# The edge stage of the graph transformer: destination rows held, and running sums built, by scans over turned tiles instead of row additions

## The chip, the cores and the metric

One NeuronCore of a Trainium2 chip. The metric is the device time of one launch in microseconds (us): the median of the runs shown.

## The reference, cut to what matters

Four graph layers follow each other over the same graph: 6250 nodes of 128 features and 100,000 edges, sorted by destination node. The third layer, the one that the change touches, is a graph transformer with 8 heads of 16 features:

```python
q, k, v = x @ Wq + bq, x @ Wk + bk, x @ Wv + bv        # (n, 8, 16) each
scores = sum(q[src] * k[dst], -1) / sqrt(16) + edge_attr @ We + be
ex = exp(scores - segment_max(scores, dst)[dst])
den = segment_sum(ex, dst)
agg = segment_sum(v[src] * (ex / den[dst])[..., None], dst)
```

For each edge the source's q and v and the destination's k are needed, and all sums run over the edges of one destination, which are neighbours because of the sorting.

## The kernel before, in words

The 100,352 (padded) edges are laid out as 128 partitions x 784 columns, each partition holding a run of consecutive edges. An edge stage goes over them in NG = 56 turns of B = 14 columns. Four of the kernel's stages work on edges in this way with gathers: stage 0 (first layer), stage 2 (the transformer), stages 3 and 4 (the two attention layers). Stage 1 ranks and sorts the edges by source (a scatter of 14 columns a turn) and then runs a sorted pass with no gather. Between the edge stages lie node stages that make tables.

In a turn g of stage 2:

- POOL waits for free rows (`rows_used`) and for the indices of the group (`idx_staged`), then issues 14 indirect gathers (L708), one per column; each brings 128 rows of 264 values (q and v) into one of two halves of `rows`. The queue runs ahead by up to two groups.
- SP loads the spread destination rows of a group (k, written only at the first edge of each destination, zeros elsewhere) from HBM into one of two halves of `dstf` (L581), after `dst_used` says that an older group was held.
- DVE waits for the gathered rows (`rows_landed`), multiplies them with the held destination rows (`held` in PSUM), reduces to scores (L1283), adds the edge bias, takes the running maximum forwards and backwards with two short scans (L2086, L2087) and writes the differences `df` (`scores_ready`). ACT takes the exponential (L1211). DVE weights the last state and the 14 value rows (two products through the helper at L1269); the second one frees the gathered rows.
- DVE then runs a loop of 28 dependent steps (`turn`, through the helper at L1280): for each column j one running sum `S3[j] = S3[j-1] * same_chain[j] + message[j]` (128 x 136) and one held row of the next group `held[j] = held[j-1] * same_chain[j] + dstf[j]` (128 x 128). `same_chain` is 1 if the edge has the destination of its predecessor and 0 otherwise. Each step waits for a semaphore of the step two before it; sums and holds alternate.
- ACT copies maxima, stages the indices of the group two ahead (L1223) and, when the sums are done, stores the 14 states to HBM from its own queue (L1232).

The attention stages 3 and 4 have no rows to hold. They keep their messages turned, feature by feature with 15 columns each in PSUM, so that one scan (L2050) along the columns builds all running sums at once; a gate of zeros and ones (`chain_gate`, written by ACT at L1188) cuts the sums where the destination or the feature changes. ACT turns the result back into rows (L1226).

The order of work is written out by hand; every engine's queue is in program order.

Of the kernel before, what the change touches and what calls it, by code (L numbers as in the profile page):

```python
# [64 lines left out]
def build(nc, a, out):  # L65
    with ExitStack() as ctx:
# [3 lines left out]
        def sem(name):  # L70
            return ctx.enter_context(nc.semaphore(name))
# [185 lines left out]
        chain_exq = psA[:, 2048:2048 + 4 * (B + 1)]  # L257
        held = psA[:, 2048:2048 + B * D].rearrange("p (b d) -> p b d", d=D)
# [41 lines left out]
        gates_ready = sem("gates_ready")  # L300
        states_turned = sem("states_turned")
# [646 lines left out]
        def _(act):  # L948
# [91 lines left out]
            for ph in range(6):  # L1040
# [149 lines left out]

                if ph >= 3:
                    act.wait_ge(n_stage, KG * (ph + 1))
                    act.wait_ge(n_kept, 3 * KG)
                    chain_gates(0)
                for it in range(IT if ph != 1 else 0):
                    for s in range(2):
                        g = it * 2 + s
                        act.wait_ge(scores_ready, g + (1 + ph * NG))
# [10 lines left out]
                        else:  # L1209
                            n = H * (B + 1)  # L1210
                            act.activation((chain_exq if ph >= 3 else exq)[:, 0:n], df[:, 0:n], ACT.Exp).then_inc(weights_ready, 1)  # L1211
# [13 lines left out]
                        if ph >= 3:  # L1225
                            act.activation(S3[:, :, 0:F], chain_msg.rearrange("p (f b) -> p b f", b=B + 1)[:, 1:B + 1, :], ACT.Copy).then_inc(states_turned, 1)  # L1226
                            if g < NG - 1:
                                chain_gates(g + 1)
                            act.wait_ge(states_turned, g + 1 + (ph - 3) * NG)
# [18 lines left out]
        def _(dve):  # L1248
# [19 lines left out]
            def tt(o_, a_, b_, op):  # L1268
                return dve.tensor_tensor(o_, a_, b_, op)  # L1269
# [489 lines left out]
            for ph in range(6):  # L1759
# [236 lines left out]
                if ph != 1:  # L1996
# [6 lines left out]
                    link(dve.memset(held[:, B - 1, :], 0.0)) if ZW[ph] == ROW else None  # L2003
# [8 lines left out]
                parts = Steps(msg_ready)  # L2012
                wide = int(ZW[ph] == ROW)
# [24 lines left out]
                def turned_messages(g, G3, Sp):  # L2038
# [4 lines left out]
                    if g:  # L2043
                        dve.wait_ge(states_turned, g + (ph - 3) * NG)  # L2044
# [5 lines left out]
                    tell(dve.tensor_tensor_scan(chain_msg, chain_gate, chain_msg, 0.0, ALU.mult, ALU.add), su)  # L2050

                def turn(it, last):
                    for s in range(2):
# [19 lines left out]
                        else:  # L2073

                            s3 = hb(sc)[:, :, 1:B + 1]
                            if ph == 2:
                                link(tt(G3[:, :, 0:D], G3[:, :, 0:D], held, ALU.mult))
                                link(red(s3.rearrange("p h b -> p b h"), h4(G3[:, :, 0:D], 8)))
                                link(stt(s3, s3, 0.25, e3[:, :, ce], ALU.mult, ALU.add))
# [10 lines left out]
                            if ph >= 3:  # L2090
                                turned_messages(g, G3, Sp)
                                continue
                            dve.wait_ge(sums_saved[s], it * 16 + (16 + 16 * IT * TURN[ph]))
                            dve.wait_ge(weights_ready, g + (1 + NG * ph))
                            e3x = hb(exq)[:, :, 1:B + 1]
                            note(tt(fixr[:, 0:F].rearrange("p (h d) -> p h d", h=H), Sp[:, 0:F].rearrange("p (h d) -> p h d", h=H),
                                    hb(exq)[:, :, 0].unsqueeze(2).to_broadcast([P, H, d1]), ALU.mult))
                            tell(tt(msgp[:, 0:B * F].rearrange("p (b h d) -> p b h d", b=B, h=H), h4(G3[:, :, V:V + F], H),
                                    e3x.rearrange("p h b -> p b h").unsqueeze(3).to_broadcast([P, B, H, d1]), ALU.mult), ru)
                            dve.wait_ge(dve_step, st.value())  # L2100
# [34 lines left out]
                if ph != 1:  # L2135
# [3 lines left out]
                    if wide:  # L2139
# [22 lines left out]
                if ph >= 3:  # L2162
                    dve.wait_ge(states_turned, (ph - 2) * NG)
# [65 lines left out]
```

## Time and profile before

| | |
|---|---|
| median of 3 runs | 6681.19 us (6679.62 to 6683.69) |
| profiled execution, span | 7599.6 us, 37104 instructions; the page gives no time of its own around the span |
| DVE busy | 4666.3 us (61%) |
| POOL busy | 4386.9 us (58%) |
| PE busy | 1283.1 us (17%) |
| ACT busy | 1410.9 us (19%) |
| DMA | 136 GB/s mean |

The span is that of one profiled execution, which is longer here than the unprofiled runs. Busy time counts each instruction from its start to its end, and instructions of one engine may overlap. In the slices of the page, stage 0 lies at about 260 to 1440 us, the ranking at 1440 to 2950, the sorted pass at 2950 to 3400, the transformer's edge stage at 3600 to 4840, the attention stages at 5160 to 6260 and 6400 to 7500.

### The profile page before, as it was taken

How to read it: one execution, taken by the hardware profiler on the slowest of the kernel's cores; microseconds unless marked ns; L12 is line 12 of the kernel's file. 1: busy time of each engine (PE TensorE's matmuls, PEld its weight loads, DVE VectorE, ACT ScalarE, POOL GpSimd, SP SyncE). 2: the span in 40 equal slices, each digit the busy share in tenths (PEclk: the TensorE clock that was granted, in tenths of full speed). 3: DMA queues.
4: the chain of work that ended last, by engine and by line, in shares of the span. 5: the costliest groups of instructions: out<-in, count | busy, mean ns of one | idle time of the engine just before them, and what ended most of it. 6: DMA issues, size and time to landing. Idle time of an engine off the chain costs nothing. (4 is left out here: it accounts for less than half of the span.)

```text
span 7599.6 us, 37104 instructions
## 1 busy us (share of the span) xinstructions
PE 1283.1 (17%) x8049; PEld 1112.1 (15%) x8049; DVE 4666.3 (61%) x9328; ACT 1410.9 (19%) x3648; POOL 4386.9 (58%) x4445
## 2 busy tenths in 40 slices
PE   7100000143443333333000000370000001000000
PEld 6100000033343333332000000250000001000000
DVE  7677777687676667996677777544443434433435
ACT  0122212220000002442000000262222211222223
POOL 1666566545565554005666666426777767777775
PEclk9555555555555555556555555585555555555555
DMA  9555445323333224773555555203333332333332
GB/s 347 179 181 185 164 161 171 120 85 103 101 109 103 95 98 157 296 268 91 176 179 174 180 179 181 85 20 93 106 99 101 101 90 66 111 102 101 97 100 80
DMA packets 338944, 1032.97 MB, mean 136 GB/s; under 512 B 100325, under 2 KB 163137, under 8 KB 331294
## 3 DMA queue, kind: packets, MB, share of 16 engines
q0 software_dynamic: 166752, 401.68, 18.9%
q1 hardware_dynamic: 116642, 342.34, 12.9%
q10 hardware_dynamic: 55324, 286.57, 10.1%
q8 instruction: 63, 1.03, 0.1%
q14 instruction: 163, 1.34, 0.1%
HBM read 602.97 MB, written 427.39 MB: 136 GB/s over the span
## 5 line engine op out<-in xcount | busy, mean ns | idle before, releaser
L708 POOL DMA_INDIRECT rows<-table,idx x3136 | 3091.7, 986 | 1446.0 <-issue 1022.3
L635 POOL DMA_INDIRECT by_src<-ebuf,place x784 | 767.8, 979 | 561.4 <-DVE place L1277 295.9
L1280 DVE SCALAR_TENSOR_TENSOR psA<-psA,cont,dstf 128x128 f32<-128x128 f32 (+1 forms) x2349 | 838.0, 357 | 291.2 <-remote 205.9
L1269 DVE TENSOR_TENSOR sc<-rows,ebuf 128x56 f32<-128x56 f32 x112 | 28.2, 252 | 1196.5 <-DMA rows<-table,idx 1196.5
L1280 DVE SCALAR_TENSOR_TENSOR sums<-sums,cont,psA 128x128 f32<-128x128 f32 (+1 forms) x1512 | 521.2, 345 | 225.0 <-remote 139.9
L934 PE MATMUL psA<-dstf,ones 128*128 128x512 f32 x10 | 9.9, 1113 | 3446.9 <-DVE dstf L2169 3446.9
L803 PE MATMUL psA<-attr,sums 128*128 128x49 f32 x1568 | 406.0, 403 | 747.4 <-DVE attr L1458 735.3
L803 PEld LDWEIGHTS psA<-attr,sums 128*128 128x128 f32 x1568 | 397.0, 326 | 761.1 <-DVE attr L1458 748.7
L934 PEld LDWEIGHTS psA<-dstf,ones 128*128 128x128 f32 x10 | 2.7, 318 | 3448.6 <-issue 3448.6
L2050 DVE TENSOR_TENSOR_SCAN psA<-rows,psA 128x1980 f32<-128x1980 f32 x112 | 480.0, 4286 | 3.9
L1211 ACT ACTIVATE psA<-df 128x60 f32<-128x60 f32 (+1 forms) x168 | 40.4, 241 | 2104.9 <-DVE df L1269 1120.4
L1269 DVE TENSOR_TENSOR psA<-rows,psA 128x1848 f32<-128x1848 f32 (+1 forms) x168 | 352.8, 2100 | 0.2
L1269 DVE TENSOR_TENSOR rows<-psA,rows 128x1792 f32<-128x1792 f32 (+2 forms) x168 | 200.1, 1192 | 213.6 <-remote 159.2
L654 POOL DMA_INDIRECT spread_wide<-rows,nidx x147 | 152.0, 1034 | 305.5 <-DVE rows L1269 220.7
L999 ACT ACTIVATE ebuf<-psA 128x1792 f32<-128x1792 f32 x56 | 93.6, 1672 | 1193.2 <-DVE psA L1280 1059.7
L715 POOL DMA_INDIRECT fixr<-states,fixi x5 | 4.7, 945 | 524.0 <-DMA states<-sums 467.3
L646 POOL DMA_INDIRECT sums<-states,nidx x245 | 251.4, 1026 | 81.0 <-issue 72.8
L1226 ACT ACTIVATE sums<-psA 128x1848 f32<-128x1848 f32 x112 | 191.5, 1710 | 459.8 <-DVE psA L2050 275.1
L1269 DVE TENSOR_TENSOR rows<-rows,psA 128x1792 bf16<-128x1792 bf16 (+3 forms) x121 | 234.4, 1937 | 52.1 <-remote 30.3
L775 PE MATMUL psA<-ebuf 128*128 128x49 bf16 x504 | 54.5, 276 | 1151.8 <-DVE ebuf L1269 989.2
L1205 ACT ACTIVATE psA<-rows,wt 128x128 f32<-128x128 f32 x784 | 232.9, 352 | 33.5 <-issue 18.8
L654 POOL DMA_INDIRECT spread_slim<-dstf,nidx x98 | 99.9, 1020 | 220.7 <-DVE aux L1280 193.3
(332 smaller groups left out, 5548.4 us busy)
## 6 DMA issues: line engine op xcount, KB each, us to landing
dstf<-spread_wide SPq DMA_DIRECT2D x168, 924.0 KB
states<-sums ACTq DMA_DIRECT2D x150, 952.0 KB, 3.7
rows<-by_src SPq DMA_DIRECT2D x55, 1035.0 KB, 5.1
states<-sums ACTq DMA_DIRECT2D x56, 1008.0 KB
spread_wide<-sums SPq DMA_DIRECT2D x56, 924.0 KB, 24.3
states<-sums ACTq DMA_DIRECT2D x56, 903.0 KB
rows<-table,idx POOLq DMA_INDIRECT x3136
msg<-low_rows SPq DMA_DIRECT2D x56, 448.0 KB
```

The source lines that it names most:

```text
L635: pool.indirect_dma_start(by_src[:, :], bass.IndirectOffsetOnAxis(ap=place[:, s, j:j + 1], axis=0), payload[:, s, j, :], None).then_inc(so ...
L646: pool.indirect_dma_start(nrows[g % NS][:, b * w:(b + 1) * w], None, states[ph - 1][:, :], bass.IndirectOffsetOnAxis(ap=nidx[:, order, k:k ...
L654: pool.indirect_dma_start(spread[ph][:, :], bass.IndirectOffsetOnAxis(ap=nidx[:, 1, k:k + 1], axis=0), zslot(ph, g)[:, b * ZW[ph]:(b + 1) ...
L708: pool.indirect_dma_start(rows[:, at:at + GW[ph]], None, table[ph][:, :], bass.IndirectOffsetOnAxis(ap=idx[:, s, j:j + 1], axis=0)).then_i ...
L775: m = pe.matmul(cells, hotS[:, :, j], hotSH[:, :, j], start=False, stop=True, skip_group_check=True)
L803: pe.matmul(t, hotT[s][:, j, :], cell[:, :, j], start=True, stop=False)
L999: act.activation(payload[:, s, :, 0:ROW].rearrange("p b (h d) -> p b h d", d=33)[:, :, :, 0:32], heldS[:, :, 0:D].rearrange("p b (h d) -> ...
L1205: m = act.activation(gated[:, j * D:(j + 1) * D], rows[:, at:at + D], ACT.Copy, scale=wt[:, s, j:j + 1])
L1226: act.activation(S3[:, :, 0:F], chain_msg.rearrange("p (f b) -> p b f", b=B + 1)[:, 1:B + 1, :], ACT.Copy).then_inc(states_turned, 1)
L1269: return dve.tensor_tensor(o_, a_, b_, op)
L1280: return dve.scalar_tensor_tensor(o_, a_, s_, b_, op0, op1)
L2050: tell(dve.tensor_tensor_scan(chain_msg, chain_gate, chain_msg, 0.0, ALU.mult, ALU.add), su)
```

## The change

In stage 2 both chains of row additions go. PSUM holds two turned tiles: `wide_held` (128 features x 15 columns) and `wide_msg` (136 x 15). ACT, ahead of each exponential, copies the last held column to the front, writes the 14 destination rows of the next group turned into `wide_held` and writes a gate of 64 x 14 values in bf16; after the sums it writes the states back as rows and a second gate of 68 x 14 values. DVE holds the rows of the next group by two scans of 64 x 15 elements each, placed between the differences and the weighting, writes the weighted messages turned, and sums them by two scans of 68 x 15 elements. The product with the held rows reads them turned and tells ACT by a new semaphore. The exponentials move from PSUM to SBUF. Stages 3 and 4 count `states_turned` from a value higher by 56.

The diff, without the declarations of the four new semaphores and most of the unchanged lines:

```diff
@@ -255,6 +255,11 @@
...
         chain_exq = psA[:, 2048:2048 + 4 * (B + 1)]
+        wide_msg = psA[:, 0:(B + 1) * 136]
+        wide_held = psA[:, 2048:2048 + (B + 1) * D]
+        wide_exq = sflat[:, 0:8 * (B + 1)]
+        acc_gate = msg[:, 0:(B + 1) * 34].bitcast(BF16)
+        hold_gate = msg[:, (B + 1) * 34:(B + 1) * 66].bitcast(BF16)
         held = psA[:, 2048:2048 + B * D].rearrange("p (b d) -> p b d", d=D)
@@ -1188,13 +1197,39 @@
...
+                def wide_gates_of(gate, feats, g):
+                    return act.activation(gate.rearrange("p (f b) -> p f b", b=B + 1)[:, :, 1:B + 1],
+                                          cont[:, g * B:(g + 1) * B].unsqueeze(1).to_broadcast([P, feats, B]), ACT.Copy)
+                def turn_held(g):
+                    view = wide_held.rearrange("p (f b) -> p f b", b=B + 1)
+                    act.wait_ge(dst_landed[g % 2], 16 + 32 * IT + 16 * (g // 2))
+                    if g:
+                        act.wait_ge(mixed2, g)
+                        act.activation(view[:, :, 0], view[:, :, B], ACT.Copy).then_inc(carried2, 1)
+                        act.wait_ge(carried2, g)
+                        act.activation(view[:, :, 1:B + 1].rearrange("p f b -> p b f"), dstf[:, g % 2, :, 0:D], ACT.Copy)
+                    else:
+                        act.wait_ge(zfirst_in, 48)
+                        act.activation(view[:, :, 0:2], zrow[:, 0:D].unsqueeze(2).to_broadcast([P, D, 2]), ACT.Copy)
+                        act.activation(view[:, :, 2:B + 1].rearrange("p f b -> p b f"), dstf[:, 0, 1:B, 0:D], ACT.Copy)
+                    wide_gates_of(hold_gate, 64, g).then_inc(turned2, 1)
                 if ph >= 3:
...
                     chain_gates(0)
+                if ph == 2:
+                    act.wait_ge(n_stage, KG * 3)
+                    turn_held(0)
+                    wide_gates_of(acc_gate, 68, 0).then_inc(wide_gates, 1)
                 for it in range(IT if ph != 1 else 0):
...
                         g = it * 2 + s
+                        if ph == 2 and g < NG - 1:
+                            turn_held(g + 1)
                         act.wait_ge(scores_ready, g + (1 + ph * NG))
@@ -1208,7 +1243,7 @@
...
                             n = H * (B + 1)
-                            act.activation((chain_exq if ph >= 3 else exq)[:, 0:n], df[:, 0:n], ACT.Exp).then_inc(weights_ready, 1)
+                            act.activation((chain_exq if ph >= 3 else wide_exq)[:, 0:n], df[:, 0:n], ACT.Exp).then_inc(weights_ready, 1)
                             act.wait_ge(sums_saved[s], it * 16 + (16 + 16 * IT * TURN[ph]))
@@ -1226,7 +1261,12 @@
...
                                 chain_gates(g + 1)
-                            act.wait_ge(states_turned, g + 1 + (ph - 3) * NG)
+                            act.wait_ge(states_turned, g + 1 + (ph - 2) * NG)
+                        if ph == 2:
+                            act.activation(S3[:, :, 0:F], wide_msg.rearrange("p (f b) -> p b f", b=B + 1)[:, 1:B + 1, :], ACT.Copy).then_inc(states_turned, 1)
+                            if g < NG - 1:
+                                wide_gates_of(acc_gate, 68, g + 1).then_inc(wide_gates, 1)
+                            act.wait_ge(states_turned, g + 1)
                         if ph:
@@ -2000,7 +2040,10 @@
...
                         link(dve.memset(chain_gate.rearrange("p (f b) -> p f b", b=B + 1)[:, :, 0], 0.0))
-                    link(dve.memset(held[:, B - 1, :], 0.0)) if ZW[ph] == ROW else None
+                    if ph == 2:
+                        for gate in (acc_gate, hold_gate):
+                            link(dve.memset(gate.rearrange("p (f b) -> p f b", b=B + 1)[:, :, 0], 0.0))
+                    link(dve.memset(held[:, B - 1, :], 0.0)) if ph == 0 else None
                     link(cp(w2p, bias[:, bb("L0_gnn_W2"), :])) if ph == 0 else None
@@ -2010,6 +2053,7 @@
...
                 parts = Steps(msg_ready)
+                mxd = Steps(mixed2)
                 wide = int(ZW[ph] == ROW)
@@ -2041,13 +2085,37 @@
...
                     if g:
-                        dve.wait_ge(states_turned, g + (ph - 3) * NG)
+                        dve.wait_ge(states_turned, g + (ph - 2) * NG)
                     note(tt(by_feature[:, :, :, 0], Sp[:, 0:F].rearrange("p (h d) -> p h d", h=H), eq[:, :, 0].unsqueeze(2).to_broadcast([P, H, d1]), ALU.mult))
...
                     tell(dve.tensor_tensor_scan(chain_msg, chain_gate, chain_msg, 0.0, ALU.mult, ALU.add), su)
+                def hold_turn(g):
+                    dve.wait_ge(turned2, g + 1)
+                    dve.tensor_tensor_scan(wide_held[:, 0:64 * (B + 1)], hold_gate, wide_held[:, 0:64 * (B + 1)], 0.0, ALU.mult, ALU.add)
+                    dve.tensor_tensor_scan(wide_held[:, 64 * (B + 1):D * (B + 1)], hold_gate, wide_held[:, 64 * (B + 1):D * (B + 1)],
+                                           0.0, ALU.mult, ALU.add).then_inc(dst_used, 1)
+                    du.add()
+                def wide_messages(g, G3, Sp):
+                    eq = hb(wide_exq)
+                    by_feature = wide_msg.rearrange("p (h d b) -> p h d b", h=H, b=B + 1)
+                    dve.wait_ge(weights_ready, g + (1 + NG * ph))
+                    if g:
+                        dve.wait_ge(states_turned, g)
+                    note(tt(by_feature[:, :, :, 0], Sp[:, 0:F].rearrange("p (h d) -> p h d", h=H), eq[:, :, 0].unsqueeze(2).to_broadcast([P, H, d1]), ALU.mult))
+                    tell(tt(by_feature[:, :, :, 1:B + 1].rearrange("p h d b -> p b h d"), h4(G3[:, :, V:V + F], H),
+                            eq[:, :, 1:B + 1].rearrange("p h b -> p b h").unsqueeze(3).to_broadcast([P, B, H, d1]), ALU.mult), ru)
+                    dve.wait_ge(dve_step, st.value())
+                    dve.wait_ge(wide_gates, g + 1)
+                    half = 68 * (B + 1)
+                    dve.tensor_tensor_scan(wide_msg[:, 0:half], acc_gate, wide_msg[:, 0:half], 0.0, ALU.mult, ALU.add)
+                    tell(dve.tensor_tensor_scan(wide_msg[:, half:2 * half], acc_gate, wide_msg[:, half:2 * half], 0.0, ALU.mult, ALU.add), su)
@@ -2074,7 +2142,9 @@
...
                             if ph == 2:
-                                link(tt(G3[:, :, 0:D], G3[:, :, 0:D], held, ALU.mult))
+                                dve.wait_ge(dst_used, du.value())
+                                tell(tt(G3[:, :, 0:D], G3[:, :, 0:D],
+                                        wide_held.rearrange("p (f b) -> p b f", b=B + 1)[:, 1:B + 1, :], ALU.mult), mxd)
                                 link(red(s3.rearrange("p h b -> p b h"), h4(G3[:, :, 0:D], 8)))
@@ -2090,14 +2160,10 @@
...
                                 continue
-                            dve.wait_ge(sums_saved[s], it * 16 + (16 + 16 * IT * TURN[ph]))
-                            dve.wait_ge(weights_ready, g + (1 + NG * ph))
-                            e3x = hb(exq)[:, :, 1:B + 1]
-                            note(tt(fixr[:, 0:F].rearrange("p (h d) -> p h d", h=H), Sp[:, 0:F].rearrange("p (h d) -> p h d", h=H),
-                                    hb(exq)[:, :, 0].unsqueeze(2).to_broadcast([P, H, d1]), ALU.mult))
-                            tell(tt(msgp[:, 0:B * F].rearrange("p (b h d) -> p b h d", b=B, h=H), h4(G3[:, :, V:V + F], H),
-                                    e3x.rearrange("p h b -> p b h").unsqueeze(3).to_broadcast([P, B, H, d1]), ALU.mult), ru)
-                            dve.wait_ge(dve_step, st.value())
+                            if ahead:
+                                hold_turn(g + 1)
+                            wide_messages(g, G3, Sp)
+                            continue
@@ -2136,7 +2202,9 @@
...
                         link(ts(hb(nf)[:, :, 1:B + 1], same_chain(0).unsqueeze(1).to_broadcast([P, H, B]), -1.0, ALU.add, BIG, ALU.mult))
-                    if wide:
+                    if ph == 2:
+                        hold_turn(0)
+                    if ph == 0:
                         dve.wait_ge(dst_landed[0], 16 + 16 * IT * ph)
@@ -2159,8 +2227,7 @@
...
                     continue
-                if ph >= 3:
-                    dve.wait_ge(states_turned, (ph - 2) * NG)
+                dve.wait_ge(states_turned, (ph - 1) * NG) if ph > 1 else None
                 if ph > 1:
```

## Rows read from the trace of the kernel before

**Rows 1.** The page's first line: the profiled span.

```profile
span 7599.6 us, 37104 instructions
```

**Rows 2.** Busy time by stretch, transformer stage: length, engines' busy us, clock, DMA.

```profile
3626.00:4818.00 1192.00, 0.00 (x0) 0.00 (x0) 866.43 (x1979) 54.60 (x275) 726.80 (x769) 0.50 0.54 176
```

**Rows 3.** Timeline, a quiet transformer turn: start us, us, engine, line, instruction.

```profile
4222.48 2.02 DVE L1269 TENSOR_TENSOR rows<-rows,psA 128x1792 f32<-128x1792 f32 x1
...
4227.82 0.28 DVE L1269 TENSOR_TENSOR df<-sc,mx 128x120 f32<-128x120 f32 x1
...
4228.55 0.30 DVE L1269 TENSOR_TENSOR fixr<-sums,psA 128x136 f32<-128x136 f32 x1 [0.44 <-ACT psA L1211]
...
4230.93 0.21 ACT L1223 ACTIVATE idx<-src 128x14 int32<-128x14 int32 x1 [2.01 <-issue]
4230.93 0.35 DVE L1280 SCALAR_TENSOR_TENSOR sums<-fixr,cont,psA 128x136 f32<-128x136 f32 x1
...
4238.47 2.02 DVE L1269 TENSOR_TENSOR rows<-rows,psA 128x1792 f32<-128x1792 f32 x1
```

**Rows 4.** Timeline: the first batch of gathers, first and last product (56).

```profile
3607.18 0.96 POOL L708 DMA_INDIRECT rows<-table,idx  x1 [0.31 <-issue]
...
3623.45 0.95 POOL L708 DMA_INDIRECT rows<-table,idx  x1 [0.30 <-issue]
...
3626.29 2.02 DVE L1269 TENSOR_TENSOR rows<-rows,psA 128x1792 f32<-128x1792 f32 x1 [9.24 <-DMA rows<-table,idx]
...
4818.44 2.02 DVE L1269 TENSOR_TENSOR rows<-rows,psA 128x1792 f32<-128x1792 f32 x1
```

**Rows 5.** Timeline, two steps of a slow transformer turn.

```profile
3665.32 0.36 DVE L1280 SCALAR_TENSOR_TENSOR psA<-psA,cont,dstf 128x128 f32<-128x128 f32 x1 [1.05 <-remote]
3666.72 0.35 DVE L1280 SCALAR_TENSOR_TENSOR sums<-sums,cont,psA 128x136 f32<-128x136 f32 x1 [1.04 <-remote]
```

**Rows 6.** Timeline, first attention stage: scans (56 in all) and gathers beside them.

```profile
5193.78 4.29 DVE L2050 TENSOR_TENSOR_SCAN psA<-rows,psA 128x1980 f32<-128x1980 f32 x1
...
5263.66 4.29 DVE L2050 TENSOR_TENSOR_SCAN psA<-rows,psA 128x1980 f32<-128x1980 f32 x1
5264.48 0.94 POOL L708 DMA_INDIRECT rows<-table,idx  x1 [0.30 <-issue]
...
5281.50 4.29 DVE L2050 TENSOR_TENSOR_SCAN psA<-rows,psA 128x1980 f32<-128x1980 f32 x1
...
5697.26 4.29 DVE L2050 TENSOR_TENSOR_SCAN psA<-rows,psA 128x1980 f32<-128x1980 f32 x1
...
5716.84 4.29 DVE L2050 TENSOR_TENSOR_SCAN psA<-rows,psA 128x1980 f32<-128x1980 f32 x1
5718.17 1.93 POOL L708 DMA_INDIRECT rows<-table,idx  x1 [0.82 <-issue]
...
6246.09 4.29 DVE L2050 TENSOR_TENSOR_SCAN psA<-rows,psA 128x1980 f32<-128x1980 f32 x1
```

**Rows 7.** Timeline, stage 0: its first and last product of a turn (56).

```profile
264.67 2.03 DVE L1269 TENSOR_TENSOR rows<-psA,rows 128x1792 f32<-128x1792 f32 x1 [8.82 <-DMA rows<-table,idx]
...
1438.95 2.02 DVE L1269 TENSOR_TENSOR rows<-psA,rows 128x1792 f32<-128x1792 f32 x1
```

**Rows 8.** Waits in the ranking (1600 to 2980 us): waiter, what for, us in total, times, longest.

```profile
DVE psA L1277 <- remote: 190.7, 12, 19.7
DVE rows L1269 <- remote: 121.8, 28, 9.6
```

**Rows 9.** Groups by form: instruction, count, busy us, mean ns, idle before.

```profile
L2050 DVE TENSOR_TENSOR_SCAN psA<-rows,psA 128x1980 f32<-128x1980 f32 x112 | 480.0, 4286 | 3.9
...
L1458 DVE TENSOR_TENSOR_SCAN attr<-ebuf,psA 128x784 f32<-128x784 f32 x56 | 100.0, 1786 | 1.9
...
L1188 ACT ACTIVATE rows<-cont 128x1848 f32<-128x1848 f32 x112 | 194.4, 1736 | 8.3 <-DVE aux L1280 8.3
L1226 ACT ACTIVATE sums<-psA 128x1848 f32<-128x1848 f32 x112 | 191.5, 1710 | 459.8 <-DVE psA L2050 275.1 <-issue 184.7
```

More of the change, by code:

```diff
@@ L300, in build @@
         gates_ready = sem("gates_ready")
+        turned2 = sem("turned2")
+        mixed2 = sem("mixed2")
+        wide_gates = sem("wide_gates")
+        carried2 = sem("carried2")
         states_turned = sem("states_turned")
```

## The prediction, made before the change was run

> **What bounds the kernel now.** I read the page first, then the stretch of the transformer edge stage, then single turns of it in the timeline, then the same in the other edge stages. A turn is one group of 14 columns of edges; each edge stage has 56.
>
> The profiled span is 7599.6 us [rows 1], the median of the runs shown is 6681.19 us: the profiled execution is 918 us (13.7%) longer than an ordinary one. The page gives no time around the span, so its own time is taken as the span. Before any term is summed it must be clear which part of the stage exists in an ordinary run.
>
> Over the stage's 1192 us DVE is busy 866 us and POOL 727 us [rows 2], neither full. A quiet turn shows why. From one product of rows and held rows to the next it takes 4238.47 - 4222.48 = 15.99 us, all of it DVE's [rows 3]: 5.62 us to the differences of scores (4222.48 to 4228.10), 0.45 us for ACT's exponential, 2.38 us for the two weighting products (4228.55 to 4230.93), then 7.54 us for 28 row additions, 0.27 us from start to start. But first to last product start make (4818.44 - 3626.29)/55 = 21.68 us a turn [rows 4]. The rest is turns such as the one in [rows 5]: each addition starts 1.40 us after the last and the trace puts the wait down to "remote", nothing that the program does. About every third turn is like it.
>
> POOL meanwhile issues 14 gathers a turn. Thirteen intervals take 3623.45 - 3607.18 = 16.27 us [rows 4], so 1.25 us each and **17.5 us for 14**. DVE starts on a batch 1.9 us after its last gather has ended (3624.40 to 3626.29). If the stalls fall away, POOL's 17.5 us bound the turn and DVE's 16.0 us lie under them.
>
> Do they fall away? The attention stages after this one are bound by gathers alone. In the first one two early scans start 17.84 us apart, two late ones 19.58, and the mean over all is (6246.09 - 5193.78)/55 = 19.13 us [rows 6]; the second is the same loop over as many turns. Against 17.5 that is 1.63 x 110 = 179 us of slowing that comes only once a stage has run for a while. The transformer stage has (21.68 - 17.5) x 55 = 230 us too much, the first edge stage (1438.95 - 264.67)/55 = 21.35, so 212 us [rows 7]. The ranking stage has 190.7 + 121.8 = 312 us of waits on "remote" [rows 8]. Together 933 us, against 918 that an ordinary execution lacks. So I take the slow turns for an effect of profiling, and 17.5 us a turn for the ordinary one. Two checks of that reading. Were the stalls real and the gathers 1.25 us, only the 179 us would explain the 918. Were the gathers 1.14 us outside the profile (16.0 us a turn), the same sum gives 3.13 x 110 + 312 + (21.68 + 21.35 - 32.0) x 55 = 1263 us, 345 too many.
>
> **The change, part by part, for one turn.**
>
> *Removed from DVE*: 14 holds and 14 sums, 7.54 us by their starts [rows 3]. Their durations are 0.35 us each, 9.8 us in all; the 15.99 us between products count, so starts decide. [...] Summed by durations the old turn would seem to be 18.3 us and the change a gain of 45 us, which I therefore don't claim.
>
> *Added to DVE*: two held scans of 64 x 15 = 960 elements and two sum scans of 68 x 15 = 1020. No row has these sizes; 784 elements take 1.786 us and 1980 take 4.286 us [rows 9], so 2.09 ns an element plus 0.147: 2.154 and 2.279 us, together 8.87 us. The gates are bf16 here, f32 in those rows. Bounds: half of it (4.4 us) if bf16 sped a scan up, 20% more (10.6) if strided or mixed operands cost; I take the line through the rows, since two of three operands stay f32 in PSUM.
>
> *Moved*: the held scans of the next turn stand between the differences and the weights, so the 0.45 us for the exponential is covered. DVE's turn: 5.62 + 0.04 + 4.31 + 0.04 + 2.38 + 4.56 + 0.04 = **16.99 us**, 1.0 more than 15.99, and 0.5 under POOL's 17.5. The cover for it is POOL; if gathers took 1.14 us it would cost 1.0 x 56 = 56 us.
>
> *ACT*: per turn one carry copy of 128 elements, a copy of 1792 into PSUM with the order turned, 896 and 952 gates, and the states out (1904). The nearest rows give 1.71 us for 1848 turned elements out of PSUM and 1.74 for 1848 gates [rows 9], so about 0.3 + 1.67 + 0.9 + 0.95 + 1.76 = 5.6 us a turn, less than a third of it. A turned write into PSUM is unmeasured: 1.6 us at the one end, twice that at the other; I take 1.7. Order matters more. ACT gets the sums of the last turn when DVE ends it, works on states and gates until 2.2 us into the new turn, passes the wait for the product (2.06 us), and has carry, rows and held gates done at 5.1 us. Behind these waits on ACT stand the exponential, the copies of maxima, the next indices and the store of states; DVE needs the first at 5.62 and the held rows at 5.66. Margin 0.5 us, so the cost is nothing; without that cover DVE waits.
>
> *Waits moved with it*: rows are freed for POOL once the weighting is done, now at 5.62 + 4.35 + 2.38 = 12.4 us instead of 8.45, plus 0.21 us for the indices [rows 3]. POOL starts the next batch but one at 17.5 - 1.9 + 0.3 = 15.9 us. The margin falls from 7.2 to 3.3 us and holds. SP's load of destination rows waits for the held scan, which ends 10.0 us into a turn; the rows are needed at 2 us two turns on, 27 us later, as much as now. SP and POOL get no instruction more or less. The store of states on ACT's queue leaves 1.8 us later a turn and has two turns' time.
>
> *Once*: two small memsets under the first gathers: nothing. The last turn has no holds: 5.62 + 0.45 + 2.38 + 4.56 + 1.76 = 14.8 us to the store of states. The last one of before takes 5.62 + 0.45 + 2.38 and 14 sums that follow on themselves, 0.35 us [rows 3] and 0.04 between, 5.5: 13.9. Plus 1 us.
>
> **Sum**: 56 x 0 + 1 = +1 us: 6681.19 + 1 = **6682 us**. On the profiled execution it is different: the steps at which it stalls are gone, and a gather-bound turn of the attention stages' kind (19.1) would take 2.5 x 56 = 140 us off its span. A shorter span is no shorter run.
>
> **Rivals.**
> *The stalls are real* (faster). For it: they stand in the trace, and the 28 chained steps are what the change removes. Against: the account of 918 us. The turn falls from 21.68 to 17.5: -234 us, 6447; if an eighth of it is real, -30 us, 6650. Chance 0.17.
> *DVE bounds the turn already* (slower). Gathers faster than 1.20 us outside the profile, the point below which more than 0.2% shows; at 1.14 or less the full 56 us, 6737; halfway 6709. For it: the 0.30 us between gathers are unexplained, and a profile that slows DVE could slow them. Against: the same account. Chance 0.17.
> *ACT comes late* (slower). If the turned copy takes 3.4 us, held rows are ready at 6.8 us, DVE's turn is 18.1, 0.6 over POOL: 0.6 x 56 = 34 us, 6715. The point from which it decides is 1.0 us of lateness. Chance 0.10.
> *The scans slow the gathers* (slower). In late attention turns a gather in the scan takes 1.93 us and the turn 19.6. With 2.1 x 56 = 118 us: 6799. Against: in the early turns a gather inside the scan takes 0.94 us [rows 6]. The Trainium skill (SBUF - State Buffer, Who interferes with whom) says that DVE holds a port pair against GpSimd for a whole instruction in a 2-port mode, and not with at most one SBUF input, which is the case of these scans; by that rule the trace's early turns are the right ones. Chance 0.04.
>
> **How the numbers follow.** No change 0.52. About 0.2%, 13 us, is what a measurement of this kernel can tell from nothing. Faster by more: 0.17. Slower: 0.17 + 0.10 + 0.04 = 0.31. Same: 0.52. The range runs from 6650 (an eighth of the stalls real) to 6745 (DVE-bound in full, and 8 us for a scan dearer than the line); it leaves out most of the first rival and the last one, about 0.19.
>
> **What would show it.** In the profile of the changed kernel: scans at 2.15 and 2.28 us; quiet turns of 17.0 to 17.5 us with DVE waiting for gathered rows; held rows' gates on ACT done before the differences; gathers still 1.25 us apart; turns of 30 us and more gone or rarer; a span shorter by some 140 us, a median unchanged. The prediction is wrong if the median falls with the span (stalls real), or if it rises by 14 to 60 us with DVE never waiting for rows (DVE-bound) or waiting for ACT's held rows.

## The result

The changed kernel takes 6750.39 us (median of 4 runs, 6729.41 to 6752.16) against 6682.44 us of the kernel before on the same chip (4 runs): ratio 1.0097, 95% interval 1.0085 to 1.0109. It is 1% **slower**, 68 us, where no change was forecast, and lies above the range.

The profiled execution of the changed kernel took 6729.41 us, 1.7 us more than its span, so this profile, unlike that of before [rows 1], shows an ordinary execution. It is the shortest of the four, though: the stretch from the transformer's last product to the first scan of the attention stages takes 346.0 us in it and 361.9 us in the second profile of the kernel before (experiment 1). In the sixteen traces without slow turns this stretch takes 346 to 365 us, whatever the kernel, and no run here says why; so whole spans of single executions are not to be compared, turns of the stage are. (In all rows DVE is VectorE, ACT is ScalarE, and POOL is GpSimd, which issues the gathers.) The page's first line, its busy times, its slices for DVE and POOL, and its group of the row gathers of all stages:

```profile
span 6727.7 us, 36151 instructions
...
PE 1273.1 (19%) x8049; PEld 1105.7 (16%) x8049; DVE 4687.9 (70%) x7985; ACT 1716.8 (26%) x3928; POOL 4347.2 (65%) x4445
...
DVE  8688888799999969976888887444444443444445
...
POOL 0677777657777750036777776347777767777775
...
L717 POOL DMA_INDIRECT rows<-table,idx x3136 | 3045.7, 971 | 983.1 <-issue 974.2
```

The groups by form of the transformer stage (columns as in [rows 9]) have the new instructions: four scans a turn at 2.14 to 2.29 us and the weighting product, now `psA<-rows,small`, which is the point to keep in mind:

```profile
L2117 DVE TENSOR_TENSOR_SCAN psA<-msg,psA 128x1020 f32<-128x1020 bf16 x56 | 128.0, 2286 | 1.9
L2118 DVE TENSOR_TENSOR_SCAN psA<-msg,psA 128x1020 f32<-128x1020 bf16 x56 | 126.6, 2260 | 0.0
L2099 DVE TENSOR_TENSOR_SCAN psA<-msg,psA 128x960 f32<-128x960 bf16 x56 | 121.0, 2161 | 18.2 <-ACT msg L1202 16.3
L1309 DVE TENSOR_TENSOR psA<-rows,small 128x1904 f32<-128x1904 f32 x56 | 120.0, 2143 | 0.0
```

The timeline of one turn of the changed kernel answers to [rows 3], with POOL's gathers around the weighting product. Before it stand the first and after it the last product of the 56 turns:

```profile
3131.63 2.02 DVE L1309 TENSOR_TENSOR rows<-rows,psA 128x1792 f32<-128x1792 f32 x1 [7.51 <-DMA rows<-table,idx]
...
3300.41 2.02 DVE L1309 TENSOR_TENSOR rows<-rows,psA 128x1792 f32<-128x1792 f32 x1 [3.26 <-issue]
...
3302.52 0.26 ACT L1211 ACTIVATE psA<-psA 128x128 f32<-128x128 f32 x1 [2.70 <-DVE rows L1309]
3302.81 1.67 ACT L1213 ACTIVATE psA<-dstf 128x1792 f32<-128x1792 f32 x1
...
3304.42 0.93 ACT L1202 ACTIVATE msg<-cont 128x896 bf16<-128x896 f32 x1
...
3305.71 0.28 DVE L1309 TENSOR_TENSOR df<-sc,mx 128x120 f32<-128x120 f32 x1
3306.03 0.30 ACT L1246 ACTIVATE small<-df 128x120 f32<-128x120 f32 x1 [0.68 <-DVE df L1309]
3306.03 2.16 DVE L2099 TENSOR_TENSOR_SCAN psA<-msg,psA 128x960 f32<-128x960 bf16 x1
...
3308.10 2.13 DVE L2100 TENSOR_TENSOR_SCAN psA<-msg,psA 128x960 f32<-128x960 bf16 x1
...
3310.05 0.94 POOL L717 DMA_INDIRECT rows<-table,idx  x1 [0.30 <-issue]
...
3310.33 2.14 DVE L1309 TENSOR_TENSOR psA<-rows,small 128x1904 f32<-128x1904 f32 x1
3311.29 1.99 POOL L717 DMA_INDIRECT rows<-table,idx  x1 [0.30 <-issue]
...
3312.51 2.29 DVE L2117 TENSOR_TENSOR_SCAN psA<-msg,psA 128x1020 f32<-128x1020 bf16 x1
3313.59 0.95 POOL L717 DMA_INDIRECT rows<-table,idx  x1 [0.30 <-issue]
3314.71 2.26 DVE L2118 TENSOR_TENSOR_SCAN psA<-msg,psA 128x1020 f32<-128x1020 bf16 x1
...
3317.00 1.76 ACT L1266 ACTIVATE sums<-psA 128x1904 f32<-128x1904 f32 x1 [4.28 <-DVE psA L2118]
...
3319.01 2.02 DVE L1309 TENSOR_TENSOR rows<-rows,psA 128x1792 f32<-128x1792 f32 x1 [2.05 <-issue]
...
4161.20 2.02 DVE L1309 TENSOR_TENSOR rows<-rows,psA 128x1792 f32<-128x1792 f32 x1 [1.98 <-issue]
```

The turn is 3319.01 - 3300.41 = 18.60 us; over the stage it is (4161.20 - 3131.63)/55 = 18.72 us. DVE works 16.6 of them and then stands 2.0 us; the row names no releaser, but its last instruction ended long before. So the turn is set by gathered rows, as forecast, and not at 17.5 us but at 18.6. What is new is the one gather of 1.99 us. It starts 0.96 us into the weighting product and ends at 3313.28, 0.81 us after the product has ended (3312.47). The gather of 3310.05 started before the product and took 0.94 us. So it goes in every turn but the last, which has no gather beside it: 55 gathers start inside the product, 0.59 to 1.20 us into it, all 55 are long (1.75 to 2.37 us) and end 0.81 us after it. The longest of the stage's other gathers takes 1.07 us. In this turn the loss is 1.99 - 0.94 = 1.05 us.

A theory follows. The change moved the exponentials from PSUM to SBUF (`small`), to the weighting product both inputs now come from SBUF, and POOL's gather beside it is held until it ends (the expectations call this the theory 'port'). The rivals were that ACT's write, the tensor they lie in, the new scans or the later freeing of rows does it, and that the slow turns of [rows 5] were real after all.

### The profile page after: what moved, and what is told of

It is laid out like the page before. It is cut to its first block and busy times, and to the rows that moved or that the text cites. A ratio compares the mean times of both kernels' runs of the same rounds, so it can differ in the third digit from the quotient of the medians.

```text
span 6727.7 us, 36151 instructions
## 1 busy us (share of the span) xinstructions
PE 1273.1 (19%) x8049; PEld 1105.7 (16%) x8049; DVE 4687.9 (70%) x7985; ACT 1716.8 (26%) x3928; POOL 4347.2 (65%) x4445
## 3 DMA queue, kind: packets, MB, share of 16 engines
q8 instruction: 63, 1.03, 0.1%
## 5 line engine op out<-in xcount | busy, mean ns | idle before, releaser
L717 POOL DMA_INDIRECT rows<-table,idx x3136 | 3045.7, 971 | 983.1 <-issue 974.2
L1320 DVE SCALAR_TENSOR_TENSOR psA<-psA,cont,dstf 128x128 f32<-128x128 f32 (+1 forms) x1566 | 560.2, 358 | 51.9 <-ACT ebuf L1010 31.7
L1320 DVE SCALAR_TENSOR_TENSOR sums<-sums,cont,psA 128x128 f32<-128x128 f32 x784 | 267.1, 341 | 30.0 <-ACT psA L1240 29.1
L1246 ACT ACTIVATE psA<-df 128x60 f32<-128x60 f32 x112 | 25.1, 224 | 867.1 <-DVE df L1309 867.1
L1309 DVE TENSOR_TENSOR psA<-rows,psA 128x1848 f32<-128x1848 f32 x112 | 233.0, 2080 | 0.1
```

The lines of the kernel that those rows point to most:

```text
L717: pool.indirect_dma_start(rows[:, at:at + GW[ph]], None, table[ph][:, :], bass.IndirectOffsetOnAxis(ap=idx[:, s, j:j + 1], axis=0)).then_i ...
L1320: return dve.scalar_tensor_tensor(o_, a_, s_, b_, op0, op1)
```

## The experiments

All kernels were compared with the kernel before on the same chip. "Turn" is the mean over the 56 turns, first to last product of rows and held rows divided by 55.

**1. The kernel before, profiled once more**, nothing edited.

> The kernel before, unchanged, for a second profile. If the slow turns of the first profile were an effect of profiling, a span near 6680 us has turns of 17.5 us in the transformer stage, bound by 14 gathers of 1.25 us, with no gather over 1.2 us there and DVE waiting some 1.5 us a turn for rows. If DVE bounded the turn in ordinary runs, it shows 16.0 us a turn and gathers that wait for free rows.

It took 6688.8 us with a span of 6687.1, 912.5 us under [rows 1] for the same program. Its waits show none on "remote" from the ranking to the end of the transformer stage, and the stage's 784 gathers take 1.12 us at most. The group of all row gathers, first and last product of the stage, and between them a weighting product with one input in PSUM and the gather that starts 0.89 us into it, not held:

```profile
L708 POOL DMA_INDIRECT rows<-table,idx x3136 | 2985.0, 952 | 987.1 <-issue 976.5
...
3134.29 2.02 DVE L1269 TENSOR_TENSOR rows<-rows,psA 128x1792 f32<-128x1792 f32 x1 [9.27 <-DMA rows<-table,idx]
...
3304.18 2.14 DVE L1269 TENSOR_TENSOR psA<-rows,psA 128x1904 f32<-128x1904 f32 x1
3305.07 0.94 POOL L708 DMA_INDIRECT rows<-table,idx  x1 [0.30 <-issue]
...
4104.99 2.02 DVE L1269 TENSOR_TENSOR rows<-rows,psA 128x1792 f32<-128x1792 f32 x1
```

The turn is 17.65 us, and both attention stages run at 17.56. The slow turns were an effect of the first profile. This is the profile that the changed kernel is to be laid beside: 18.72 - 17.65 = 1.07, times 55 = 59 us of the 68. The gathers' own busy time says the same: 3045.7 - 2985.0 = 60.7 us more for as many gathers.

The 17.65 us are a mean. Most turns take 17.1 to 17.9 us, but one in nine takes 20.5 to 23.7 because its rows land late, and the three behind it take 16.0 or little more, as their rows are already there. POOL issues evenly meanwhile (1.26 us from gather to gather over the stage), so the mean is still POOL's. Why those rows land late is open.

**2. The changed kernel with the exponentials in PSUM.** The second held scan is made to wait for ACT's write, which now goes into the columns of `psA` right behind `wide_held`.

```
-        wide_exq = sflat[:, 0:8 * (B + 1)]
+        wide_exq = psA[:, 3968:3968 + 8 * (B + 1)]
...
+                    if g:
+                        dve.wait_ge(weights_ready, g + NG * ph)
```

> The kernel after with the exponentials put back into PSUM (and DVE's wait for them moved between the two held scans). Theory 'port': in the kernel after the weighting product reads two SBUF operands, rows and exponentials, and the gather that POOL starts beside it ends only 0.8 us after the product; with the exponentials in PSUM no gather is over 1.2 us, the turn falls from 18.7 to 17.5 us, and the time by 56 x 1.2 = 67 us to about 6685, no different from before. Rival 'rows freed late' (POOL waits because the weighting is 4 us later in the turn) and rival 'scans or ACT slow the gathers': nothing changes, 6750 within 10 us.

6685.06 us (11 runs), ratio 1.0005, interval 0.9996 to 1.0014. The whole loss is gone and the turn is 17.65 us. The gather that starts 0.96 us into the product takes 0.95 us:

```profile
3308.62 2.14 DVE L1309 TENSOR_TENSOR psA<-rows,psA 128x1904 f32<-128x1904 f32 x1
3309.58 0.95 POOL L717 DMA_INDIRECT rows<-table,idx  x1 [0.30 <-issue]
```

**3. The kernel before with its exponentials in SBUF**, that part of the change alone.

```
-        exq = psA[:, B * max(FW):B * max(FW) + 8 * (B + 1)]
+        exq = sflat[:, 0:8 * (B + 1)]
```

> The kernel before with nothing but the exponentials moved from PSUM to SBUF. Theory 'port': one gather of about 2.0 us in nearly every turn of the transformer stage, the turn rises from 17.5 to about 18.6 us, the time by 58 to 67 us to 6740 to 6750, the whole loss of the change without any of its scans. Rivals 'rows freed late' and 'scans or ACT': no difference from before, within 10 us of 6682.

6751.61 us, ratio 1.011, interval 1.0094 to 1.0126, turn 18.89 us. So the loss comes without scans, carries or any work moved. All 55 gathers that start inside the product are held, 1.95 to 2.90 us; one of them, and one outside the product:

```profile
3336.78 2.15 DVE L1269 TENSOR_TENSOR psA<-rows,small 128x1904 f32<-128x1904 f32 x1
3337.64 2.10 POOL L708 DMA_INDIRECT rows<-table,idx  x1 [0.30 <-issue]
3340.04 0.94 POOL L708 DMA_INDIRECT rows<-table,idx  x1 [0.30 <-issue]
```

**4. The held scans behind the messages**, so that rows are freed 4.3 us earlier in the turn: `hold_turn(g + 1)` moved below `wide_messages(g, G3, Sp)`.

> The kernel after with the held scans of the next group moved behind the sum scans, so that rows are freed 4.3 us earlier in the turn; the exponential's 0.45 us are then uncovered on DVE. Theory 'port': the product still stands beside a gather, so the turn stays near 18.6 us and the time near 6750, within 12 us. Rival 'rows freed late': the turn falls to 17.5 us and the time to about 6685.

It did neither: 6793.89 us, ratio 1.017, interval 1.0154 to 1.0186, turn 19.52 us. Rows freed earlier bring nothing. The trace shows why it is slower still. The gather falls elsewhere in the product: in 27 turns the gather starts just after the product and is held for nearly all of it:

```profile
3607.59 2.14 DVE L1309 TENSOR_TENSOR psA<-rows,small 128x1904 f32<-128x1904 f32 x1
3607.69 2.86 POOL L717 DMA_INDIRECT rows<-table,idx  x1 [0.31 <-issue]
```

It ends 0.82 us after the product, as before. The price is thus product's end less the gather's start less 0.14 us (0.95 less 0.81): 1.04 us at a start 0.96 us in, 1.90 us at 0.10 us in. The median turn here is 19.46 us, 17.5 + 1.9, that of the changed kernel 18.58, 17.5 + 1.1.

**5. The kernel before with a second exponential written to SBUF**, which nobody reads: `if ph == 2: act.activation(sflat[:, 0:n], df[:, 0:n], ACT.Exp)`.

> The kernel before, with ACT writing the exponentials a second time, into the SBUF tile that the kernel after uses; nobody reads it, the weighting products still read PSUM. Theory 'port' (what counts is that DVE reads a second operand from SBUF): no gather over 1.2 us, the same time as before within 10 us. Rival 'ACT's write into SBUF disturbs the gathers': up to the whole 60 us slower.

6680.74 us, ratio 1.0007, interval 0.9997 to 1.0016, no long gather. ACT's write is not the cause.

**6. The changed kernel with its exponentials in another SBUF tensor:** `wide_exq = msg[:, 1024:1024 + 8 * (B + 1)]`.

> The kernel after, but the exponentials lie in an unused part of another SBUF tile than before. If any second SBUF input of the weighting product holds the gather beside it, nothing changes: 6750 us, turns of 18.6 us with one gather of about 2 us that ends 0.8 us after the product. If it was the place of the exponentials (the tile of the first edge stage's small tensors), the long gathers go and the time falls to about 6685.

6747.82 us, ratio 1.0104, interval 1.0087 to 1.0121, turn 18.71 us. Where in SBUF they lie doesn't matter:

```profile
3309.86 2.15 DVE L1309 TENSOR_TENSOR psA<-rows,msg 128x1904 f32<-128x1904 f32 x1
3310.80 2.00 POOL L717 DMA_INDIRECT rows<-table,idx  x1 [0.30 <-issue]
```

**7. The changed kernel with the weighting product in two halves** of 7 columns each: `for lo in (0, B // 2)` around it, with `lo:hi` in place of all columns.

> The kernel after, exponentials in SBUF, with the weighting product cut into two instructions of 7 columns (about 1.1 us each). Theory 'port, held for the whole instruction': the gather that starts 0.96 us into the product is let in when the first half ends, is 0.95 to 1.3 us long instead of 1.99, the turn is 17.6 to 17.9 us and the time 6690 to 6705. If DVE takes the port again at once for the second half, the gather still ends 0.8 us after the whole product: turn 18.6 to 18.8 us, 6750. Rival 'rows freed late': 6750 either way.

6692.54 us, ratio 1.0017, interval 1.0007 to 1.0026, turn 17.78 us. In 41 of 55 turns the gather starts 0.94 to 1.00 us in and gets in when the first half ends:

```profile
3305.80 2.21 DVE L1309 TENSOR_TENSOR psA<-rows,small 128x952 f32<-128x952 f32 x2
3306.76 1.01 POOL L717 DMA_INDIRECT rows<-table,idx  x1 [0.30 <-issue]
```

The other 14 start earlier in a half, take 1.24 to 1.82 us and end 0.81 us after that half. So the hold is one instruction long. Both inputs stay in SBUF here, and most of the loss is gone.

**8. and 9. Any product with two SBUF inputs?** Two kernels from experiment 2 with one unread product of 640 elements more a turn, ahead of the product of rows and held rows.

```
+   tt(msg[:, 1024:1664], cont[:, 0:640], digits[:, 0:640], ALU.mult)
...
+   tt(msg[:, 1024:1664], cont[:, 0:640], psA[:, 2048:2688], ALU.mult)
```

> The kernel with the exponentials in PSUM, and one more DVE product a turn that nobody reads, of 640 elements with both inputs in SBUF, ahead of the product of rows and held rows. If two SBUF inputs hold a gather, one gather a turn is longer than 0.95 us and ends 0.8 us after this product, and no gather elsewhere; the product is only some 0.75 us long, so it costs up to 1.6 us where a gather falls into it. If holding needs something that only the weighting product has (its size, its strides, the exponentials), all gathers stay at 0.95 us.

> The twin of the last kernel: the same extra product of 640 elements in the same place, with its second input in PSUM. If it is the second SBUF input that holds a gather, all gathers stay at 0.95 us here; if any added product with an SBUF output does it, they are as long as in the twin.

One run each, 6669.64 and 6692.06 us; all gathers that start inside the product take 0.95 to 0.96 us in both. It tells nothing: the product is 0.83 us long, and DVE's start is tied to the last gather, so that the next one starts 0.67 us into it or later (17 do in each kernel), when little or none is left to hold.

**10. and 11. The same product straight ahead of the weighting products** (for the twin its second input is now `psA[:, 0:640]`).

> The kernel with the exponentials in PSUM and the unread product of 640 elements, both inputs in SBUF, now straight ahead of the weighting products, where a gather starts 0.4 us behind it in most turns. If a DVE instruction with two SBUF inputs holds a gather that starts inside it, that gather ends some 0.8 us after the product: 1.2 to 1.5 us instead of 0.95, in most turns, and turns of 17.8 to 18.1 us. If size or strides of the weighting product matter, all stay at 0.95 us.

> Its twin with the second input of the extra product in PSUM. If it is the second SBUF input that holds the gather, every gather takes 0.95 us and the turn 17.6 us; if any product with an SBUF output in that place does it, the gathers are as long as in the twin.

6692.42 and 6678.74 us in one run each, and inconclusive again. The turn shifted until the product ended where a gather starts. In one turn a gather did start 0.53 us into the product with two SBUF inputs; it took 1.08 us and ended 0.80 us after it. One gather is no proof.

**12. and 13. A product of 960 elements in place of the second held scan**, which is shorter than the scan and so leaves DVE slack. Half of the features of the held rows are not computed, so both kernels leave a needed result out.

```
+   tt(wide_held[:, 64 * (B + 1):D * (B + 1)], ebuf[:, 0:960], ebuf[:, 960:1920], ALU.mult).then_inc(dst_used, 1)
...
+   tt(wide_held[:, 64 * (B + 1):D * (B + 1)], ebuf[:, 0:960], wide_held[:, 64 * (B + 1):D * (B + 1)], ALU.mult).then_inc(dst_used, 1)
```

> The kernel with the exponentials in PSUM; the second held scan of a turn (2.13 us) is left out and a plain product of 960 elements, about 1.15 us, both inputs in SBUF and written to PSUM, stands in its place, so half of the held rows are not computed. DVE's turn shrinks to about 15.6 us, gathers stay the bound. If any DVE instruction with two SBUF inputs holds a gather that starts inside it, most turns have one gather that ends about 0.8 us after this product, 1.2 to 1.9 us long, and the turn grows above 17.6 us by what it is longer than 0.95. If holding belongs to the weighting product alone, all gathers stay at 0.95 us and turns at 17.6.

> Its twin: the same product with its second input in PSUM (the held rows as they are). If it is the second SBUF input that holds a gather, no gather is longer than 0.95 to 1.1 us and turns are 17.6 us. If any product in that place does it, the gathers are as long as in the twin.

This pair decides. Both kernels have the same instructions but for the second input. The kernel with two SBUF inputs, its product and the gather that starts 0.70 us into it:

```profile
3413.49 1.14 DVE L1309 TENSOR_TENSOR psA<-ebuf 128x960 f32<-128x960 f32 x1
3414.19 1.25 POOL L717 DMA_INDIRECT rows<-table,idx  x1 [0.30 <-issue]
```

Its twin, with a gather that starts 0.73 us in:

```profile
3406.64 1.14 DVE L1309 TENSOR_TENSOR psA<-ebuf,psA 128x960 f32<-128x960 f32 x1
...
3407.37 0.95 POOL L717 DMA_INDIRECT rows<-table,idx  x1 [0.30 <-issue]
```

With two SBUF inputs 56 of 56 such gathers take 1.21 to 1.61 us and end 0.81 us after the product; with one, 56 of 56 take 0.95. The turns are 17.96 and 17.62 us, so 0.34 us a turn for holds of 0.3 to 0.65. Strides and size of the weighting product are not needed. The times, one run each, are 6692.75 and 6681.43 us; 11 us apart where 0.34 x 55 is 19, which single runs of these kernels do not settle, as those of the kernel before scatter by 20.

**14. and 15. What the scans cost DVE when nothing covers them.** The kernel before and that of experiment 2 with 12 gathers a turn instead of 14, `for j in range(B - 2 if ph == 2 else B)` and the waits to match; the rows of the last two columns of each group are not gathered.

> The kernel before with 12 instead of 14 gathers a turn in the transformer stage (leaves out the gathers of the last two columns of each group, old rows are used). POOL then needs 15.0 us a turn and DVE's 15.99 us bound it: turn about 16.0 us, 1.65 less than 17.65, time down by 90 us to about 6590. Were the turn not bound by gathers, nothing would change.

> The kernel after with the exponentials in PSUM and 12 gathers a turn (same rows left out). It shows what the scans cost DVE where nothing covers them: by the prediction's sum 16.99 us a turn against 15.99, so 56 us more than the kernel before with 12 gathers, about 6645. If removing 28 chained steps were worth more than the scans cost, it would be below 6590.

6589.64 us (ratio 0.9861, interval 0.9845 to 0.9878) and 6620.01 us (0.9919, 0.9903 to 0.9936). In both DVE never waits for rows, and the turns are 15.99 and 16.59 us. That first one is the quiet turn of [rows 3] to the hundredth, and that 12 gathers in place of 14 take 1.66 us off a turn shows that gathers bound the kernel before. The change costs DVE 0.60 us a turn; 0.60 x 55 = 33 us, and the two times differ by 30. The expectation of 56 us was too high. In the trace of the second, one turn from product to product (the rows of `mx<-nf,fm` and of the first gather are read further down):

```profile
3300.51 2.02 DVE L1309 TENSOR_TENSOR rows<-rows,psA 128x1792 f32<-128x1792 f32 x1
...
3305.38 0.41 DVE L2160 TENSOR_TENSOR_SCAN mx<-nf,fm 128x120 f32<-128x120 f32 x1
3305.49 1.05 POOL L717 DMA_INDIRECT rows<-table,idx  x1 [0.30 <-issue]
...
3306.14 2.16 DVE L2099 TENSOR_TENSOR_SCAN psA<-msg,psA 128x960 f32<-128x960 bf16 x1
...
3308.21 2.14 DVE L2102 TENSOR_TENSOR_SCAN psA<-msg,psA 128x960 f32<-128x960 bf16 x1
...
3310.25 0.28 DVE L1309 TENSOR_TENSOR psA<-sums,psA 128x136 f32<-128x136 f32 x1
3310.44 2.14 DVE L1309 TENSOR_TENSOR psA<-rows,psA 128x1904 f32<-128x1904 f32 x1
...
3312.61 2.29 DVE L2119 TENSOR_TENSOR_SCAN psA<-msg,psA 128x1020 f32<-128x1020 bf16 x1
...
3314.81 2.26 DVE L2120 TENSOR_TENSOR_SCAN psA<-msg,psA 128x1020 f32<-128x1020 bf16 x1
...
3317.10 2.02 DVE L1309 TENSOR_TENSOR rows<-rows,psA 128x1792 f32<-128x1792 f32 x1
```

The second scan of a pair starts 2.07 and 2.20 us after the first, which take 2.16 and 2.29 us. As with the additions of [rows 3], starts count and not durations.

**What the traces hold besides.** The same hold stands in stretches that no experiment touched, the profile of [rows 1] among them. In the first edge stage two DVE products follow each other whose inputs `digits` and `ebuf` both lie in SBUF; the first of them takes 1.1 us. From that first profile:

```profile
866.33 1.52 DVE L1269 TENSOR_TENSOR ebuf<-digits,ebuf 128x1792 bf16<-128x1792 bf16 x2
866.66 1.57 POOL L708 DMA_INDIRECT rows<-table,idx  x1 [0.30 <-issue]
```

There 24 gathers start inside the first product. Nineteen take 1.04 to 1.86 us and end 0.82 us after it; the five others started within 0.04 us of its start and took 0.94 or 0.95 us. The small scans of a turn have two SBUF inputs too: in the last turn shown, the gather 0.11 us into `mx<-nf,fm` takes 1.05 us and ends 0.75 us after it, as 53 gathers of that stage do (1.03 to 1.07 us). In the sixteen traces without slow turns every gather of the transformer stage that takes 1.0 to 1.2 us starts inside a DVE instruction with two SBUF inputs. Large DVE instructions with an input in PSUM hold none: in experiment 1's trace 342 gathers start well inside the long attention scans, 91 inside the weighting product, and none takes over 0.96 us.

## Why the prediction was wrong

- **The slow turns**: read rightly. The working made 933 us of them. Experiment 1 lacks 912.5 us, and by stages 222 in the transformer stage (230 forecast), 179 in the first edge stage (212), 173 in the attention stages (179) and 286 in the ranking (312, the waits on "remote", none of which is left): 860 us. The rest lies in the stretches between, which the working left out.
- **What bounds**: gathers, at 1.25 us each and 17.5 us a turn; 17.65 measured, right. Of the 0.15, 0.11 is one pause of POOL in every ninth batch, 1.3 us instead of 0.3, in nearly all kernels with 14 gathers (3.4 in that of experiment 4); its cause is open.
- **DVE's sum**: a rise from 15.99 to 16.99 us forecast, from 15.99 to 16.59 measured. The scans' durations of 2.154 and 2.279 us were right within 0.03, but summing them broke the prediction's own rule that starts decide: by starts the two held scans take 4.11 us to the weighting (3306.14 to 3310.25, 4.35 forecast) and the two sum scans 4.49 (4.60 forecast), as the next instruction starts about 0.1 us before a scan's end. It is covered, so the error cost nothing.
- **ACT**: gates ready at 5.1 us, 4.94 measured (3304.42 + 0.93 - 3300.41); the copy in turned order takes 1.67 us, 1.7 was taken. It comes before the differences.
- **Rows freed at 12.4 us**: measured 12.06, and harmless, as experiment 4 shows.
- **The step that failed** is the sentence "SP and POOL get no instruction more or less", taken to mean that POOL's gathers stay 1.25 us apart, together with a part of the change that was never costed: the exponentials move from PSUM to SBUF. The write is as cheap as before (experiment 5). What it makes of the reader, a DVE product with two SBUF inputs, lengthens one gather a turn by some 1.05 us, on the engine that bounds the stage. The term missing is 1.07 x 55 = 59 us. The rest of the 68, some 9 us, is not explained; the interval of the ratio reaches from 57 to 73 us and so covers it.
- **The rivals**: "the scans slow the gathers" had the right victim and the wrong culprit. Gathers that start inside the new scans take 0.95 us in the turn above, and none of the 342 in the attention scans of experiment 1 is long, so the 1.93 us of [rows 6] went with the slow turns. Neither the stalls, nor DVE, nor ACT decided. The changed kernel's own profile was forecast some 140 us shorter than that of before; it is 872 us shorter, because this execution had no slow turns at all.

The cost could have been read ahead of the change: the products of the first edge stage, with their long gathers, stand in the very profile from which the rows were taken. The prediction named the case of at most one SBUF input for the scans and did not ask which instruction of the changed kernel falls outside it. The Trainium skill (SBUF — State Buffer, Who interferes with whom) also says that a DVE instruction with two SBUF inputs contends with a GpSimd instruction that reads SBUF, since its second input comes by the read interface that both share. The runs agree, 56 of 56 against 0 of 56, if the gather's instruction counts as one that reads SBUF, which its indices in `idx` suggest and no run tests.

The rows give the price as well. A product of 2.15 us against gathers 1.25 us apart has one that starts 0 to 1.25 us into it. The gather of 1.57 us in the first profile started 0.33 us into a product of 1.10 us, so it was held by 0.62 of the 0.77 us that were left, 0.15 less than what was left. By that a turn loses 0.75 to 2.0 us and the stage 41 to 110 us, an estimate. The four kernels with that product whole have turns of 18.71 to 19.52 us, 58 to 103 us in the stage over the 17.65, and took 68 to 115 us longer in all.

## What to carry to other kernels

When a change moves a small operand between PSUM and SBUF, cost the instruction that reads it and not only the one that writes it: count the SBUF inputs of every large DVE instruction that stands beside indirect gathers. If POOL bounds the stage, keep one input in PSUM, or cut the product so that no piece covers a gather for long. Before such a change, search the profile at hand for gathers that are longer than the others and see what ran beside them. And when a profiled span is far above the runs' times, take a second profile of the same kernel before any stall in it is priced.

## What the runs showed of the hardware

- A gather that starts inside a DVE product with two SBUF inputs ends 0.81 or 0.82 us after the product, whatever its own start (0.75 us after a scan with two SBUF inputs). As a free gather takes 0.95 us, a product with 0.14 us or less left costs nothing: 17 gathers of experiment 8 took 0.96 us at most. A gather that started 0.28 us ahead of the product went through (0.94 us), and so did five that started up to 0.04 us into one.
- The phase sets the price, and a schedule tied to the gathers keeps its phase: 1.05 us a turn in the changed kernel, 1.9 in about half the turns of experiment 4, nothing to speak of in experiments 8 and 10.
- A profiled execution of one core can be slowed by 14% in stretches (7599.6 against 6687.1 us), with DVE's waits put down to "remote".
- Replacing 28 short additions by four scans and the copies around them gains nothing here: 7.54 us of starts became 8.60 us, of which some 0.45 us are won back because the exponential is covered. No variant with all its gathers was faster than the kernel before beyond the runs' spread, as 14 gathers still take 17.5 us a turn.
